# Masks transposed by DMA instead of TensorE, in a four-layer graph kernel on one core

## Chip, cores and metric

One NeuronCore of one Trainium2 chip. The metric is device time in microseconds (us) of one execution of the whole program. A difference under about 0.5% is not told from no change here.

## What is computed

x is 8192 x 128 (f32); adj is 8192 x 8192 (int32 zeros and ones, symmetric, ones on the diagonal, under 1% ones). Four layers, each added to x and layer-normalised:

```python
x = _layernorm(x + _L0_gnn_ref(x, adj, L0_gnn_W, L0_gnn_attn_src, L0_gnn_attn_dst), axis=-1)  # 4-head attention over neighbours
x = _layernorm(x + _L1_gnn_ref(x, adj), axis=-1)                                              # maximum over neighbours
x = _layernorm(x + _L2_gnn_ref(adj, x, L2_gnn_attn), axis=-1)                                 # 1-head attention
x = _layernorm(x + _L3_gnn_ref(x, L3_gnn_W, L3_gnn_a, adj, 8192), axis=-1)                    # attention, small weights dropped,
                                                                                              # times the number of valid neighbours
```

## The kernel before

P is 128, T = N/P = 64 tiles, CT is 8 tiles, CW = CT*P = 1024 rows make a chunk, NC = 8 chunks. The program is a row of phases with a barrier of all engines behind each: `operands0`, `read_and_sum0`, `finish0`, `parts1`, `maxima1`, `finish1`, `attend` (t2), `finish2`, `attend` (t3, called gated), `finish3`.

**operands0** makes the right-hand sides of layer 0: for each of the 64 column tiles, three bf16 parts of 264 values each (4 heads x 2 x 33), written to DRAM as `rhs0`.

**read_and_sum0** does two jobs at once. Job one, `adjacency`: adj is read in pieces of 128 x 1024 (`raw`, 512 KB). ScalarE turns each piece into `neg` (0 where there is an edge, -2^100 where there is none; bf16, 8 instructions of 128 x 128 each with a row sum into `here`), SyncE stores it to DRAM as `negn`; TensorE transposes its eight 128 x 128 blocks into a PSUM bank (`turn`), ScalarE turns the bank into a 0/1 mask (`show`), SyncE stores it as `maskT`, the transposed mask, in blocks. Job two, `chunk`: for each chunk of 1024 rows and each column tile j (a step, 64 in a chunk, 512 in all), SyncE brings the transposed mask of two steps (`columns`, 512 KB, four buffers), VectorE makes `m1` (four `scalar_tensor_tensor`, one a head, L447, two buffers), and TensorE multiplies mask (L492) and m1 (L496) blocks by R, the whole of `rhs0` held in SBUF, into seven PSUM banks (with places in them for the eighth tile). The adjacency of chunk 0 goes ahead of all sums; that of chunk c+1 is interleaved with the sums of chunk c (`pieces`). The VectorE, TensorE and ScalarE programs are a loop over the chunks whose body is a whole chunk written out (64 steps); the last chunk is written out by itself. At the end of a chunk TensorE closes its banks (L504), ScalarE copies them to `st` (`collect`), TensorE opens them again (L485), and SyncE loads the next `negs` (row scores, one buffer, L394) once VectorE has finished with the old ones. VectorE also keeps `full`, maxima of neighbour counts by tile and by pair of tiles (`tallied`), which `parts1` turns into loop bounds.

**maxima1** (layer 1) goes over 256 pairs of column tiles: SyncE brings 512 KB of `maskT` (L764, four buffers), TensorE counts prefixes (L792), and then loops over ranks with one-hot products (L801), VectorE selects (L868) and takes maxima (L877). Its loops are hardware loops with short bodies.

**attend** is written out, not looped: VectorE makes scores from `negn` (L1133), merges (L1142) and, when gated, drops small weights (L1148); ScalarE takes exponentials; TensorE transposes the weights (L1241), and multiplies (L1257). When gated, TensorE also counts valid neighbours from `maskT`: 512 groups, each a 256 KB load (`column_mask`, L1087, two buffers) and eight matmuls of one column (`neighbours`, L1271).

All DMAs but the stores of sums are issued by SyncE, in program order: where SyncE waits for one, all that stands behind waits too.

## Time and profile before

| | us |
|---|---|
| median of 3 runs | 11714.61 (11707.44 to 11748.36) |
| the profiled execution: its own time | 11731.86 |
| its span, first to last instruction | 11730.1 |
| `read_and_sum0`: first load to last store | 175.9 to 3312.7 |
| of it, the first multiply of VectorE (L447) | 435.3 |
| `maxima1`: first mask load to last count | 3572.5 to 7881 |
| `attend` t3: first and last column mask load | 9778.6 to 11577.3 |

Busy time is the union of an engine's instructions, so one instruction's duration can be longer than the distance to the next. The names of DMA rows are out<-in. "issue" as a releaser means that the engine waited for nothing that the profile shows.

### The profile page before, as it was taken

Reading aid. Unit: us, or ns where it says so; the run is one execution under the profiler, and the core shown is the slowest. Engines: PE = TensorE matmul, PEld = TensorE weight load, DVE = VectorE, ACT = ScalarE, POOL = GpSimd, SP = SyncE. Lnnn points to the kernel's source line nnn. Section 1 sums busy time; section 2 is a strip of 40 time slices with the busy share of each in tenths; the row PEclk is TensorE's granted clock in tenths of the full one; section 3 lists DMA queues with packets and bytes.
Section 4 is the critical chain, followed back from the end, with each engine's and each line's share of the span. In section 5 each row is a group of like instructions: output and inputs, shape, how many; then the busy total and the mean of one; then the engine's idle time right before and its main releaser. Section 6 shows DMA issues by size and latency. Waiting matters only on the chain. (4 is left out here: it accounts for less than half of the span.)

```text
span 11730.1 us, 321051 instructions
## 1 busy us (share of the span) xinstructions
PE 9769.3 (83%) x114024; PEld 7283.6 (62%) x114424; DVE 9915.8 (85%) x10989; ACT 5223.2 (45%) x11905; POOL 3.2 (0%) x6
## 2 busy tenths in 40 slices
PE   2588888888927999999999999983999955888884
PEld 1588888888823444444444444433999955888884
DVE  3488888888967888888888888878999968999997
ACT  3755655556001111111111111113999946888883
POOL 0000000000000000000000000000000000000000
PEclk6799999999968999999999999996999977999997
DMA  5876777777232111111111111112333324444443
GB/s 201 276 243 234 254 241 241 244 241 248 91 106 76 32 30 30 32 30 32 30 30 32 30 32 32 32 54 109 100 100 100 100 69 163 153 151 151 153 151 119
DMA packets 979630, 1400.81 MB, mean 119 GB/s; under 512 B 52930, under 2 KB 639298, under 8 KB 975684
## 3 DMA queue, kind: packets, MB, share of 16 engines
q1 hardware_dynamic: 951876, 1364.77, 35.6%
q10 hardware_dynamic: 26752, 21.47, 0.6%
q8 instruction: 777, 12.73, 0.4%
q14 instruction: 225, 1.84, 0.0%
HBM read 1050.45 MB, written 335.58 MB: 118 GB/s over the span
## 5 line engine op out<-in xcount | busy, mean ns | idle before, releaser
L801 PE MATMUL p_rowv<-p_hot,p_parts 128*128 x16529 | 3886.8, 382 | 124.3 <-DVE p_hot L868 14.6
L801 PEld LDWEIGHTS p_rowv<-p_hot,p_parts 128*128 x16920 | 1653.7, 98 | 2300.6 <-issue 689.9
L877 DVE TENSOR_TENSOR p_best<-p_rowv,p_best x2050 | 2507.5, 1223 | 442.6 <-PE p_rowv L801 370.1
L447 DVE SCALAR_TENSOR_TENSOR p_s_m<-p_s_negs,p_s_d,p_s_mask 128x1024 bf16<-128x1024 f32 x2048 | 2472.3, 1279 | 388.5 <-PE p_s_acc L496 293.0
L496 PE MATMUL p_s_acc<-p_s_R,p_s_m 128*128 128x66 bf16 x49152 | 2194.2, 194 | 152.5 <-issue 152.2
L855 ACT CAST p_order<-p_count 128x512 bf16<-128x512 f32 x1032 | 579.3, 587 | 3836.8 <-PE p_count L792 3836.8
L1257 PE MATMUL p_acc<-p_vals,p_wT 128*128 128x128 f32 x16384 | 2042.4, 279 | 0.2
L496 PEld LDWEIGHTS p_s_acc<-p_s_R,p_s_m 128*128 128x128 bf16 x49152 | 1895.1, 98 | 174.4 <-issue 173.7
L1257 PEld LDWEIGHTS p_acc<-p_vals,p_wT 128*128 128x128 f32 x16384 | 1951.6, 195 | 5.5 <-ACT p_wT L1205 3.8
L492 PE MATMUL p_s_acc<-p_s_R,p_s_mask 128*128 128x132 bf16 (+1 forms) x13824 | 1423.2, 217 | 106.2 <-DVE p_s_m L447 56.7
L868 DVE TENSOR_SCALAR p_hot<-p_order,p_turn 128x1024 bf16 x2820 | 1310.4, 480 | 237.7 <-issue 214.3
L534 ACT ACTIVATE p_s_neg<-p_s_raw 128x128 bf16<-128x128 int32 x4096 | 1205.3, 309 | 165.3 <-DMA p_s_raw<-in_adj 127.4
L1241 PE MATMUL p_pT<-p_ident,p_v 128*128 128x128 f32 x8192 | 1103.1, 279 | 134.9 <-DVE p_v L1148 71.6
L1133 DVE CUSTOM_DVE_ANT_0 p_v<-p_dall,p_neg 128x2048 f32<-128x2048 f32 x512 | 1170.3, 2286 | 20.2 <-DMA p_neg<-negn 19.9
L1142 DVE SCALAR_TENSOR_TENSOR p_v<-p_v,p_low 128x2048 f32<-128x2048 f32 x512 | 1170.1, 2285 | 14.0 <-ACT p_v L1198 14.0
L1195 ACT ACTIVATE p_low<-p_v,p_off 128x2048 f32<-128x2048 f32 x512 | 1028.1, 2008 | 120.5 <-DVE p_off L1117 100.5
L1198 ACT ACTIVATE p_v<-p_v,p_off 128x2048 f32<-128x2048 f32 x512 | 1027.0, 2006 | 16.7
L1241 PEld LDWEIGHTS p_pT<-p_ident,p_v 128*128 128x128 f32 x8192 | 916.1, 142 | 145.9 <-issue 144.9
L1205 ACT COPY p_wT<-p_pT 128x1024 f32<-128x1024 f32 x896 | 882.8, 1006 | 243.2 <-PE p_acc L1257 208.1
L546 ACT ACTIVATE p_s_maskt<-p_s_bank 128x1024 bf16<-128x1024 bf16 x512 | 528.5, 1032 | 886.2 <-PE p_s_bank L479 885.9
L492 PEld LDWEIGHTS p_s_acc<-p_s_R,p_s_mask 128*128 128x128 bf16 x13824 | 828.3, 98 | 121.7 <-DVE p_s_m L447 73.5
L534 ACT ACTIVATION_READ_ACCUMULATOR p_s_neg<-p_s_raw 128x1 f32 x4096 | 817.3, 202 | 0.0
(201 smaller groups left out, 3451.5 us busy)
## 6 DMA issues: line engine op xcount, KB each, us to landing
p_s_raw<-in_adj SPq DMA_DIRECT2D x512, 512.0 KB, 6.1
p_neg<-negn SPq DMA_DIRECT2D x512, 512.0 KB, 4.0
p_mask<-maskT SPq DMA_DIRECT2D x258, 512.0 KB, 4.0
negn<-p_s_neg SPq DMA_DIRECT2D x512, 256.0 KB, 5.9
maskT<-p_s_maskt SPq DMA_DIRECT2D x512, 256.0 KB, 4.7
p_s_mask<-maskT SPq DMA_DIRECT2D x256, 512.0 KB, 4.5
p_mT<-maskT SPq DMA_DIRECT2D x512, 256.0 KB, 4.4
p_s_negs<-rows SPq DMA_DIRECT2D x8, 2048.0 KB, 9.8
```

What stands on the lines that cost most here:

```text
L447: last = nc.vector.scalar_tensor_tensor(m1[:, j % 2, hd].rearrange("p (t c) -> p t c", c=P), negs[:, hd].rearrange("p (t c) -> p t c", c=P ...
L492: nc.tensor.matmul(where.rearrange("p (h c) -> p h c", c=HW), mask[:, i, t, k], R[:, j, part, hs, 1], start=False, stop=False, skip_group_ ...
L496: last = nc.tensor.matmul(place(t, hd), m1[:, k, hd, t * P:(t + 1) * P], R[:, j, part, hd].rearrange("p u c -> p (u c)"), start=False, sto ...
L534: last = nc.scalar.activation(neg[:, r, b * P:(b + 1) * P], raw[:, r, b * P:(b + 1) * P], ACT.Copy, bias=NEG, scale=-NEG, accum_out=here[: ...
L801: last = nc.tensor.matmul(rowv[:, bass.ds(s % ROWS, 1), h].rearrange("p a c -> p (a c)"), parts[:, part, bass.ds(pair * 2 + side, 1)].rear ...
L868: return nc.vector.tensor_scalar(hot[:, side, bass.ds(s % RING, 1)].rearrange("p a c -> p (a c)"), order[:, k, side], turn[:, bass.ds(rank ...
L877: nc.vector.tensor_tensor(cols_, rowv[:, bass.ds((s + ROWS - LAG) % ROWS, 1)].rearrange("p a h c -> p (a h c)"), cols_, ALU.max).then_inc( ...
L1133: nc.vector.tensor_tensor_reduce(out=v[:, n % VS], in0=dall[:, q * QW:(q + 1) * QW], in1=neg[:, n % NS], scale=1.0, scalar=4 * NEG, op0=AL ...
L1142: nc.vector.scalar_tensor_tensor(v[:, n % VS], v[:, n % VS], 0.0, low[:, n % 2], ALU.max, ALU.max, accum_out=zpart[:, t, q:q + 1]).then_in ...
L1195: nc.scalar.activation(low[:, n % 2], v[:, n % VS], ACT.Exp, bias=off[:, 1, t:t + 1], scale=SLOPE).then_inc(high_ok, 1)
L1241: last = nc.tensor.transpose(pT[:, g % PS, b * P:(b + 1) * P], v[:, n % VS, c:c + P], ident[:])
L1257: last = nc.tensor.matmul(acc[:, t % 2, :P], wT[:, g % WS, b * P:(b + 1) * P], vals[:, j], start=False, stop=j == T - 1, skip_group_check= ...
```

## The change

The natural (not transposed) 0/1 mask `maskn` is stored beside `negn`, and every reader of `maskT` takes its part by a transposing DMA (`dma_start_transpose`) of 1024 rows x 128 columns of `maskn`, 256 KB each: one for each step of `read_and_sum0`, two for each pair of `maxima1`, one for each group of `attend` t3. `turn`, `show`, the stores of `maskT` and ScalarE's row sums go. Adj is read in pieces of 128 x 2048 (1 MB, 32 a chunk), and ScalarE makes `one` and `neg` from each in one instruction apiece; 36 pieces go ahead of the first sums, the others are stored one every second step. R is not held: each step loads its 128 x 856 of `rhs0`, which has 64 more columns, ones in column j of tile j, so that a further matmul per tile counts neighbours on TensorE. `negs` has two buffers. TensorE and VectorE loop over 4 steps (16 iterations a chunk); the chunks are written out. The sums have eight banks. In t3 each count goes into a column of its own, and `finish3` adds the 64 up.

```diff
-        RING = 4
-        SPREAD = T - 4
-        R = sb("s_R", [P, T, 3, HEADS, 2, HW], BF16)
+        PIECE = N // 4
+        NPC = CT * 4
+        LEAD = 4
+        RING = 4
+        STEPS = 4
+        NI = T // STEPS
+        FIRST = NPC + LEAD
+        negs = sb("s_negs", [P, 2, HEADS, CW], F32)
+        rhs = sb("s_rhs", [P, STEPS, R0W], BF16)
+        mask = sb("s_mask", [P, STEPS, CW], BF16)
...
+            def store(q):
+                sp.wait_ge(cast_ok, q * 2 + 2)
+                sp.dma_start(part_of(maskn, q), one[:, q % RING]).then_inc(one_st[q % RING], 16)
+                sp.dma_start(part_of(negn, q), neg[:, q % RING]).then_inc(neg_st[q % RING], 16)
+            def step(g):
+                ch, j = divmod(g, T)
+                r = g % STEPS
+                if g >= STEPS:
+                    sp.wait_ge(m1_used, 2 + g - STEPS + 1)
...
+                sp.dma_start_transpose(mask[:, r], maskn_rows[ch * CW:(ch + 1) * CW, j * P:(j + 1) * P]
+                                       ).then_inc(mask_in[r], 16)
+                sp.dma_start(rhs[:, r], rhs0[:, j]).then_inc(rhs_in[r], 16)
...
+            for ch in range(NC):
                 for j in range(T):
+                    q = piece_at(ch, j)
+                    if ch * T + j + STEPS - 1 < NC * T:
+                        step(ch * T + j + STEPS - 1)
+                    if q is not None:
+                        if q + RING - 1 < ALL:
+                            load(q + RING - 1)
+                        store(q)
...
+                with dve.Fori(0, NI) as i:
+                    for k in range(STEPS):
+                        dve.wait_ge(mask_in[k], (ch * NI + i + 1) * 16)
+                        dve.wait_ge(m1_used, ch * T + i * STEPS + k + 1)
+                        for hd in range(HEADS):
+                            last = nc.vector.scalar_tensor_tensor(
+                                m1[:, k % 2, hd], negs[:, ch % 2, hd],
+                                hd_cols[:, bass.ds(i * STEPS + k, 1), hd:hd + 1].rearrange("p a c -> p (a c)"),
+                                mask[:, k], ALU.is_lt, ALU.mult)
+                        last.then_inc(m1_ready, 1)
...
+                with pe.Fori(0, NI) as i:
+                    for k in range(STEPS):
+                        pe.wait_ge(rhs_in[k], (ch * NI + i + 1) * 16)
+                        pe.wait_ge(m1_ready, ch * T + i * STEPS + k + 1)
+                        for t in range(CT):
+                            tile = slice(t * P, (t + 1) * P)
+                            nc.tensor.matmul(acc[:, t, U0W:U0W + T], mask[:, k, tile], rhs[:, k, RW:], start=False,
+                                             stop=False, skip_group_check=True)
...
+            def cast_one(r):
+                nc.scalar.copy(one[:, r], raw[:, r]).then_inc(cast_ok, 1)
+            def cast_neg(r):
+                nc.scalar.activation(neg[:, r], raw[:, r], ACT.Copy, bias=NEG, scale=-NEG).then_inc(cast_ok, 1)
@@ maxima1
-                sp.dma_start(mask[:, q % RING].rearrange("p t b c -> p t (b c)"),
-                             maskT[ch * CT:(ch + 1) * CT, :, 2 * pr:2 * pr + 2, :].rearrange("t p b c -> p t (b c)")
-                             ).then_inc(mask_in[q % RING], 16)
+                for b in range(2):
+                    sp.dma_start_transpose(mask[:, q % RING, b],
+                                           maskn_rows[ch * CW:(ch + 1) * CW, (2 * pr + b) * P:(2 * pr + b + 1) * P]
+                                           ).then_inc(mask_in[q % RING], 16)
@@ attend
-                    sp.dma_start(mT[:, g % 2], maskT[t, :, u * GBK:(u + 1) * GBK, :]).then_inc(maskt_in[g % 2], 16)
+                    sp.dma_start_transpose(mT[:, g % 2].rearrange("p b c -> p (b c)"),
+                                           maskn_rows[u * GBK * P:(u + 1) * GBK * P, t * P:(t + 1) * P]
+                                           ).then_inc(maskt_in[g % 2], 16)
...
-                        last = nc.tensor.matmul(acc[:, t % 2, P:P + 1], mT[:, g % 2, b], maskv[:, j],
-                                                start=False, stop=j == T - 1, skip_group_check=True)
+                        last = nc.tensor.matmul(acc[:, t % 2, P + j:P + j + 1], mT[:, g % 2, b], maskv[:, t],
+                                                start=False, stop=True, skip_group_check=True)
@@ finish3
+            sp.dma_start(near[:], sums[:, :, P:P + T + 1].rearrange("t p c -> p t c")).then_inc(loaded, 16)
...
+            link(nc.vector.tensor_reduce(stat[:, 0], near[:, :, :T].rearrange("p t n -> p n t"), AX.X, ALU.add))
```

## Rows read from the trace of the kernel before

**Rows 1.** The page: span, and busy time of each engine

```profile
span 11730.1 us, 321051 instructions
PE 9769.3 (83%) x114024; PEld 7283.6 (62%) x114424; DVE 9915.8 (85%) x10989; ACT 5223.2 (45%) x11905; POOL 3.2 (0%) x6
```

**Rows 2.** One line's instructions, L394: a chunk's first load of scores, first and last start

```profile
L394 SPq DMA_DIRECT2D p_s_negs<-rows x8: 359/360/1576, 423.2 to 2985.8; - x8
```

**Rows 3.** Busy by stretch: startup, one interleaved chunk, the last chunk, t3

```profile
240.00:300.00 60.00, 18.60 (x149) 14.36 (x150) 0.90 (x4) 60.00 (x314) 0.00 (x0) 0.50 0.95 324
800.00:1166.00 366.00, 326.05 (x8398) 318.90 (x8398) 311.60 (x272) 215.37 (x1091) 0.00 (x0) 0.96 0.71 241
2995.00:3310.00 315.00, 294.15 (x7886) 283.78 (x7886) 306.31 (x256) 1.09 (x5) 0.00 (x0) 0.99 0.19 57
9778.00:11584.00 1806.00, 1586.71 (x16431) 1537.14 (x16431) 1763.33 (x1813) 1469.67 (x1012) 0.00 (x0) 0.97 0.48 149
```

**Rows 4.** Waits between 800 and 1166 us: who for whom, us, times, longest

```profile
DVE p_s_m L447 <- PE p_s_acc L496: 45.8, 28, 3.8
...
PE p_s_acc L496 <- issue: 22.1, 19, 2.3
...
DVE p_s_m L447 <- DMA p_s_negs<-rows: 10.0, 1, 10.0
...
PE p_s_acc L492 <- issue: 6.5, 7, 2.2
PE p_s_acc L485 <- issue: 5.1, 1, 5.1
```

**Rows 5.** Timeline of TensorE in the last chunk: start, us, engine, line

```profile
3102.81 0.34 PE L492 MATMUL p_s_acc<-p_s_R,p_s_mask 128*128 128x132 bf16 x3
...
3102.99 0.52 PE L496 MATMUL p_s_acc<-p_s_R,p_s_m 128*128 128x66 bf16 x12
...
3103.35 0.34 PE L492 MATMUL p_s_acc<-p_s_R,p_s_mask 128*128 128x132 bf16 x3
```

**Rows 6.** Timeline of TensorE in a chunk that is interleaved: one `turn`

```profile
2408.58 0.61 PE L479 MATMUL p_s_bank<-p_s_identb,p_s_neg 128*128 128x128 bf16 x8
2409.03 0.34 PE L492 MATMUL p_s_acc<-p_s_R,p_s_mask 128*128 128x132 bf16 x3
```

**Rows 7.** DMA queues between 800 and 1166 us: packets, MB, share of 16 engines

```profile
q1 hardware_dynamic: 60463, 85.24, 68.3%
...
q8 instruction: 67, 1.10, 1.2%
```

**Rows 8.** All DMA queues between 4000 and 5000 us, in `maxima1`

```profile
q1 hardware_dynamic: 62400, 31.46, 11.0%
q14 instruction: 2, 0.02, 0.0%
```

**Rows 9.** DMA queue of SyncE between 8200 and 9300 us, in t2 (negn in 4 KB rows)

```profile
q1 hardware_dynamic: 28963, 105.44, 31.1%
```

**Rows 10.** DMA issues on the page: KB each, us to landing

```profile
p_mask<-maskT SPq DMA_DIRECT2D x258, 512.0 KB, 4.0
...
p_mT<-maskT SPq DMA_DIRECT2D x512, 256.0 KB, 4.4
```

**Rows 11.** Groups of instructions: count, busy us, mean ns of one, idle before

```profile
L552 ACT COPY p_s_st<-p_s_acc 128x396 f32<-128x396 f32 x56 | 22.8, 520 | 451.3 <-PE p_s_acc L504 451.3
```

**Rows 12.** More of them: ScalarE on 2048 columns, VectorE on 8192

```profile
L1195 ACT ACTIVATE p_low<-p_v,p_off 128x2048 f32<-128x2048 f32 x512 | 1028.1, 2008 | 120.5 <-DVE p_off L1117 100.5 <-DVE p_v L1142 19.8
...
L1350 DVE TENSOR_REDUCE p_h_stat<-p_h_h 128x64 f32<-128x8192 f32 x1 | 8.7, 8686 | 0.0
```

**Rows 13.** Mask loads of `maxima1` and t3 by line, first and last start

```profile
L1087 SPq DMA_DIRECT2D p_mT<-maskT x512: 319/430/1867, 9778.6 to 11577.3; - x171
L764 SPq DMA_DIRECT2D p_mask<-maskT x258: 359/360/10783, 3572.5 to 7816.2; - x129
```

More of the change, by code:

```diff
@@ L388, in begin @@
-            def begin(ch):
-                for r in range(RING):
-                    sp.wait_ge(maskt_st[r], (ch + 1) * (NPC // RING) * 16)
-                for i in range(RING - 1):
-                    columns(ch, i)
-                sp.wait_ge(chunk_cmp, ch + 1)
-                sp.dma_start(negs[:], rows[0:HEADS, ch * CW:(ch + 1) * CW].partition_broadcast(P)).then_inc(negs_in, 16)
-            def chunk(ch, more):
-                begin(ch)
-                for j in range(T):
-                    i = j // 2 + RING - 1
-                    if j % 2 == 0 and i < T // 2:
-                        columns(ch, i)
-                    if more:
-                        if j == 0:
-                            for p in range(RING - 1):
-                                load(ch + 1, p)
-                        for p in pieces(j):
-                            adjacency(ch + 1, p)
-                if more:
-                    store_mask(ch + 1, NPC - 1)
@@ L411, in _, with load @@
[L411 to L421 removed]
+            def load(q):
+                if q >= RING:
+                    sp.wait_ge(cast_ok, (q - RING + 1) * 2)
+                sp.dma_start(raw[:, q % RING], part_of(adj_t, q)).then_inc(raw_in[q % RING], 16)
@@ new lines, in scores @@
+            def scores(ch):
+                if ch >= 2:
+                    sp.wait_ge(chunk_cmp, ch - 1)
+                sp.dma_start(negs[:, ch % 2], rows[0:HEADS, ch * CW:(ch + 1) * CW].partition_broadcast(P)
+                             ).then_inc(negs_in[ch % 2], 16)
+            for q in range(RING - 1):
+                load(q)
+            sp.dma_start(hd_cols[:], d0_cols).then_inc(loaded, 16)
+            scores(0)
+            for q in range(FIRST):
+                load(q + RING - 1)
+                store(q)
@@ new lines, in _ @@
+            for g in range(STEPS - 1):
+                step(g)
+            for ch in range(NC):
+                for j in range(T):
+                    q = piece_at(ch, j)
[3 more added lines that the diff above has]
+                        if q + RING - 1 < ALL:
+                            load(q + RING - 1)
+                        store(q)
+                    if j == 2 * STEPS and ch + 1 < NC:
+                        scores(ch + 1)
@@ new lines, in _ @@
+            nc.vector.memset(zero[:], 0.0).then_inc(zero_ok, 1)
+            dve.wait_ge(loaded, 16)
+            for ch in range(NC):
+                dve.wait_ge(negs_in[ch % 2], (ch // 2 + 1) * 16)
+                with dve.Fori(0, NI) as i:
[8 more added lines that the diff above has]
+                        last.then_inc(m1_ready, 1)
@@ L456, in chunk @@
                 dve.wait_ge(m1_ready, (ch + 1) * T)
                 dve.sem_inc(chunk_cmp, 1)
-            nc.vector.memset(zero[:], 0.0).then_inc(zero_ok, 1)
-            nc.vector.memset(full[:], NEG * 2 * P)
-            dve.wait_ge(loaded, 48)
-            nc.vector.tensor_copy(identb[:], ident[:]).then_inc(ident_ok, 1)
-            dve.wait_ge(ident_ok, 1)
-            dve.sem_inc(chunk_cmp, 1)
-            for t in range(CT):
-                tallied(0, t)
-            with dve.Fori(0, NC - 1) as ch:
-                chunk(ch, True)
@@ L469, in _ @@
-            chunk(NC - 1, False)
+                if ch:
+                    tallied(ch - 1)
+            tallied(NC - 1)
         @blk.tensor
         def _(pe):
-            def turn(c, p):
-                r = p % RING
-                pe.wait_ge(cast_ok, c * NPC + p + 1)
-                if p or not isinstance(c, int):
-                    pe.wait_ge(shown, c * NPC + p)
-                for b in range(PB):
-                    last = nc.tensor.transpose(bank[:, b], neg[:, r, b * P:(b + 1) * P], identb[:])
-                last.then_inc(turned, 1)
@@ L560, in chunk @@
-            def chunk(ch, more):
-                if more:
-                    for j in range(T):
-                        for p in pieces(j):
-                            cast(ch + 1, p)
-                            if p >= 1:
-                                show(ch + 1, p - 1)
-                    show(ch + 1, NPC - 1)
-                collect(ch)
-            act.sem_inc(acc_copied, 2)
-            act.sem_inc(st_out, 16)
-            for p in range(NPC):
-                cast(0, p)
-                if p >= 1:
-                    show(0, p - 1)
@@ L582, in build @@
+            act.wait_ge(st_out, 16 * NC)
     phase(read_and_sum0)
```

305 lines of the change are left out of this document (110 added, 195 removed).

## Prediction

> **What bounds the kernel now.** I read the page first [rows 1]: VectorE is 85% busy, TensorE 83%. Such a mean hides what bounds each stage, so I cut it by stage [rows 3]: DMA is at 0.71 in read_and_sum0, where the change has all its parts, and lower in the two later phases that get a transposing DMA each.
>
> Chunks start 366 us apart: (2985.8 - 423.2) / 7 [rows 2]; the last, without adjacency, takes about 317. In it VectorE is 306.3 of 315 us busy with 256 instructions [rows 3]: 1.197 us each, 4.79 a step of four. The timeline has TensorE's prices [rows 5]: it does one tile (3 matmuls of 132 columns in 0.18 us, 12 of 66 in 0.36) in 0.54 us, a step of eight in 4.33. So 64 steps of VectorE are 306 us: that is the floor. In an interleaved chunk a `turn` adds 0.45 us [rows 6], 4.78 a step, as much as VectorE; m1 has two buffers, so no TensorE stall can be absorbed. The waits of such a chunk [rows 4]: VectorE idles 45.8 us for TensorE and 10.0 for the scores; TensorE idles 22.1 + 6.5 + 5.1 = 34 us for "issue". What is issue? The instruction queue fetches 67 blocks, 1.10 MB a chunk [rows 7]; 131 matmuls and as many weight loads in 64 steps are 16,768 instructions, 65 B each, so the written-out chunk is fetched anew each time, beside data DMAs at 0.71 of the engines [rows 3]. The 5.1 us is the jump back to the chunk's start. 306 + 46 + 10 = 362 of 366: VectorE, held up by TensorE's fetches and the boundary.
>
> **The change, part by part.** *TensorE's work a step.* A tile now has a matmul of 64 columns (0.03 us, the price of 66), 3 of 132 and 12 of 66: 0.57 us, 4.56 a step instead of 4.78. VectorE's four stay at 1.197: same elements and types. The ring of two m1 buffers closes in 4.79 + 4.56 and two semaphore hops, against 2 x 4.79: 0.23 is left for the hops, just enough (before, with 4.78 of TensorE, it was not: 306 + 46). The waits and addresses now come from registers after such a wait; bounds 0 (hidden behind a 1.2 us instruction) and 0.1 a step (all in the ring). I take 0.02: 4.81 x 64 = 308 us.
>
> *TensorE's fetches.* The loop body is 4 x 256 = 1024 instructions, at 65 B 67 KB. In maxima1, whose loop body over four pairs is 112 matmuls and 112 loads (15 KB), q8 fetches nothing in 1000 us [rows 8]: a short body stays. A body of 1.10 MB doesn't [rows 7]. 67 KB is nearer to the first (4.5 times, against 16). I take it as kept: the 34 us go. If not, see the rivals. The Trainium skill (Runtime: NRT & Kernel Launch, Instruction fetch mechanics) gives TensorE 128 KiB, 2048 instructions, by which the body stays; but it also says that a taken branch whose target isn't in the current 2-page window forces a fetch, which would speak against this loop. No row decides between 15 KB and 1.10 MB.
>
> *The boundary.* Scores have two buffers: the 10 us wait goes. TensorE closes, ScalarE copies eight banks (one of 396 columns is 0.52 us [rows 11]; of 460, at most 0.6, 4.8 in all), TensorE opens: about 5 us idle, plus `tallied`, under 2 us on VectorE and beside it. A chunk bound by the engines is 308 + 6 = 314 us.
>
> *DMA.* This is what could take its place. Packet prices: 62,400 packets of 504 B in 11.0% of 16,000 engine-us are 28.2 ns each [rows 8]; 28,963 of 3,640 B in 31.1% of 17,600 are 189 ns [rows 9]; a line through both is 2.3 ns + 0.0513 ns per B. Before: 68.3% of 366 = 250 us on q1 [rows 7], of which mask reads, 32 x 1040 x 28.2 ns / 16 = 59, so 191 for 69 MB of adj, stores and scores. After: the same traffic, in rows twice as long, 191; R, 64 x 128 packets of 1,712 B (90 ns) / 16 = 46; sums 4; transposes 64 x 1024 rows of 256 B: 15.5 ns each by the line, 64 us; if a short row costs as much as one of 504 B, 115. Sum 305 to 356, against 314 for the engines. Before's startup ran at 0.95 of the engines and 324 GB/s [rows 3], so such loads are sustained. That a transpose costs more than a plain read of the same rows no row excludes; I take 1.3 times the lower value, 83: 324 us, and 8 more for transfers that don't overlap at boundaries. A chunk: 332, a gain of 34. In seven chunks -238; the last has no adjacency, 314 instead of 317: -3.
>
> The Trainium skill (DMA: Bandwidth & Descriptors, Latency and other measured facts) has 261 GB/s for such a transposing DMA; 16.8 MB a chunk would be 64 us, and the chunk 314 us, bound by the engines: seven times 18 us less than forecast.
>
> *ScalarE.* 16 casts with row sums and a `show` become 2 instructions of 2048 columns a 1 MB piece, 2.0 us each [rows 12]: 32 x 4.0 = 128 us a chunk, from 215 [rows 3]. Not on the path: nothing.
>
> *Startup.* Before, from 176 us on, 33.6 MB of adj read, as much stored, and R's 13 MB: 80 MB; first multiply at 435. Now 36 pieces of 2.1 MB = 75.5 MB and no R: at 324 GB/s 233 us, ScalarE 36 x 4.0 = 145 beside. First multiply at about 415: -20.
>
> *SyncE's order.* step(g) waits until step g-4 is used, two steps (9.6 us) before VectorE needs it; in between stands up to one load and two stores, 2.1 MB, 6 us at 340 GB/s. Landing unhindered takes 4.0 us [rows 10]. It fits, closely; it is part of the 8 us.
>
> *maxima1.* Two transposes a pair of 16.5 us, (7816.2 - 3572.5) / 257 [rows 13], issued two pairs ahead, DMA at 11% [rows 8]: up to some 30 us of landing are hidden. 0.
>
> *t3.* VectorE is the bound: 1763 of 1806 us [rows 3]; two groups take 7.04 us, (11577.3 - 9778.6) / 511 x 2 [rows 13]. A buffer is loaded after its matmuls: 0.43 issue + 4.4 landing [rows 10] + 0.35 matmuls = 5.2 of 7.04. A transpose has 1024 packets; p_mask's 1024 packets landed in 4.0 us [rows 10]. So landing 4.4 to 5.5, under 6.2, where it begins to bind. `collect` copies 63 more columns 64 times, at 8.7 us for 8192 [rows 12] 0.07 each: +4.
>
> *Ends.* finish3: a reduction of 4096 elements, half of 8.7 us [rows 12], and 8192 packets of 260 B, 15.6 ns each over 16 engines, 8 us: +12. operands0: a store of 128 B pieces beside the load of x: 0; if it delays the end, 5.
>
> **Sum.** 11731.9 - 238 - 3 - 20 + 4 + 12 = 11487, against the profiled execution, which was 17 above the median of the runs: 11470 as a median. Its own range: chunks at 314 give 11350, at 350 11600.
>
> **Rivals.** *A, the transpose is dear (slower).* Let it take t us of all 16 engines; a chunk of DMA is 241 + 64 t (191 + 46 + 4). It reaches 366 at t = 1.95, against 0.99 by packets. At t = 3 a chunk is 433, seven times +67; in t3 a pair of groups needs 1.6 + 6 us of DMA against 7.04, about +150: near 12,350. For it: the transposed side is written in many short pieces, and no row shows one; against: nothing in the trace. The trace has no price for this operation at all, so 0.25. The Trainium skill (VectorE: DVE Perf Modes, The three transpose paths) has 1309 ns for one 128 x 128 block; if eight queued up, a step would be 10.5 us. That is beyond the range and has 0.03 of the 0.25.
>
> *B, the loop is fetched anew each iteration (slower).* Each of 16 iterations pays the jump, 5.1 us [rows 4], and the streaming stalls of 29 us stay: a chunk of 308 + 82 + 29 + 6 = 425 at worst, 396 without streaming. Eight chunks at 396: 7 x 30 + 79 - 20 + 16 = +285: 12,000. 0.10.
>
> *C, t3 binds on the landing (slower or less gain).* Two groups take L + 0.8; at L = 8, 8.8 instead of 7.04, x 256 = +450, net 11,920. For it: SyncE issues both masks behind the row mask's wait; against: light load, 0.48. 0.06.
>
> *D, DMA and engines get into each other's way:* the deadline of 9.6 us is missed often, chunks stay near 360: 11,690. 0.09.
>
> *Forecast:* 0.50. By the cases, with 0.5% (about what a measurement of this kernel can tell from no change) as the bound: faster takes the forecast and the better parts of C and D, 0.55; same, the rest of D, 0.08; slower 0.37. The range takes in all but the cheapest outcomes under 11,340 and the dear end of A.
>
> **What would show it.** Chunk distance 332; "issue" near 0 on TensorE and q8 under 10 blocks a chunk (else B); waits of VectorE for the mask's DMA (A, D), DMA share about 0.95; first multiply near 415; t3's L1133 span unchanged at 7.04 us (else C); maxima1 unchanged. The prediction is wrong if a transpose takes over 2 us of the engines.

## The result, and the profile after

The changed kernel takes 11611.7 us (median of 4 runs, 11604.3 to 11615.0) against 11718.8 us for the kernel before on the same chip (4 runs): ratio 0.9904, 95% interval 0.9885 to 0.9923. It is 107 us faster, where 245 were forecast. The profiled execution's span is 11613.1 us, 117 less than before [rows 1].

From the page: the span, busy time of each engine, and the queue that fetches instructions (q8) over the whole run.

```profile
span 11613.1 us, 311107 instructions
...
PE 9631.1 (83%) x112903; PEld 7125.5 (61%) x112904; DVE 9907.0 (85%) x10884; ACT 4463.7 (38%) x3673; POOL 3.1 (0%) x6
...
q8 instruction: 270, 4.42, 0.2%
```

Three lines by source line, each with its first and last start: the matmul that opens the banks of a chunk (L449), VectorE's multiply (L431) and what it sat idle for, ScalarE's copies of the sums (L511).

```profile
L449 PE MATMUL p_s_acc<-p_s_zero x64: 357/367/592, 179.1 to 2861.6; 128*128 128x460 bf16 x64
```

```profile
L431 DVE SCALAR_TENSOR_TENSOR p_s_m<-p_s_negs,p_s_d,p_s_mask x2048: 1273/1280/1287, 383.7 to 3171.5; 128x1024 bf16<-128x1024 f32 x187
...
  DMA p_s_mask<-maskn: 440.7, 181
  PE p_s_acc L465: 64.6, 65
```

```profile
L511 ACT COPY p_s_st<-p_s_acc x64: 542/582/630, 738.6 to 3180.9; 128x460 f32<-128x460 f32 x64
```

The same opening and the same copies in the kernel before; its first multiply starts at 435.3.

```profile
L485 PE MATMUL p_s_acc<-p_s_zero x56: 358/590/593, 417.1 to 2997.5; 128*128 128x462 bf16 x56
...
L552 ACT COPY p_s_st<-p_s_acc x56: 489/519/557, 795.4 to 3311.4; 128x396 f32<-128x396 f32 x56
```

From these comes the measure that all runs below are told by: the distance of chunks, (last opening - first multiply) / 7 = (2861.6 - 383.7) / 7 = 354.0 us, against (2997.5 - 435.3) / 7 = 366.0 before and a forecast of 332. The ledger to the last copy of the sums, between the same points of both kernels: first multiply 435.3 to 383.7, -51.6; seven chunks, -84.3; last chunk, 2861.6 to 3180.9 = 319.3 against 2997.5 to 3311.4 = 313.9, +5.4; together -130.5. Behind it the lines of `maxima1` start 131 and 129 us earlier than [rows 13] (first and last), so that phase is unchanged; the phases between it and t3 take 7 us less; t3's mask loads span 1801.0 us against 1798.7; what follows t3 is 17 us longer.

Busy time by stretch, the columns of [rows 3]: startup, one interleaved chunk, the last chunk.

```profile
240.00:300.00 60.00, 0.00 (x0) 0.00 (x0) 0.00 (x0) 44.46 (x24) 0.00 (x0) 0.50 1.02 419
800.00:1166.00 366.00, 315.96 (x8403) 305.65 (x8399) 316.40 (x264) 124.39 (x74) 0.00 (x0) 0.99 1.07 288
2995.00:3150.00 155.00, 148.61 (x4023) 144.88 (x4024) 151.47 (x126) 0.00 (x0) 0.00 (x0) 1.00 0.43 97
```

The waits of that chunk, as in [rows 4]: who for whom, us, times, longest.

```profile
DVE p_s_m L431 <- DMA p_s_mask<-maskn: 42.5, 28, 8.3
...
DVE p_s_m L431 <- PE p_s_acc L465: 6.7, 5, 2.8
...
PE p_s_acc L465 <- issue: 3.4, 3, 1.2
```

Its DMA queues, which answer to [rows 7], and the issues of the transposing DMA (median us to landing).

```profile
q1 hardware_dynamic: 94149, 103.58, 106.0%
...
q8 instruction: 4, 0.07, 0.1%
...
p_s_mask<-maskn SPq DMA_TRANSPOSE x67, 9.2
```

The 45.8 us of VectorE's idle time behind TensorE and the 10.0 behind the scores are gone, as forecast. In their place stand 42.5 us of waiting for the transposed mask. The DMA engines went from 0.71 to 1.07 of their time (the times of packets are added up, so a share above 1 means that they overlap; it does not say how much more would go through), and the mask, which lands in about 3 us when the queue is quiet (see the last section), takes 9.2 here, against 9.6 of room. The longest of the 28 waits, 8.3 us, is one that every chunk has (5.9 to 9.2 us, some 70 us after its start): it stands behind the load of 2 MB of scores, after which the next transposing DMA holds SyncE for 10.6 us. So a second buffer took away the wait for the scores, and their load still costs a wait for the mask. In the last chunk, with no adjacency, VectorE is 98% busy again.

The queue of SyncE over one pair of steps, from the timeline (start, duration, instruction), shows the same from the issuing side: it has hardly a gap, because a transposing DMA now holds the queue for 3 to 4 us. Its shortest time in the run is 1.16. One pair of steps takes SyncE 10.8 us (996.51 to 1007.30), where VectorE's eight multiplies need 9.6.

```profile
996.51 3.69 SPq L373 DMA_TRANSPOSE p_s_mask<-maskn  x1
1000.25 0.58 SPq L375 DMA_DIRECT2D p_s_rhs<-rhs  x1
1000.87 0.43 SPq L358 DMA_DIRECT2D p_s_raw<-in_adj  x1
1001.35 0.43 SPq L362 DMA_DIRECT2D maskn<-p_s_one  x1
1001.82 0.43 SPq L363 DMA_DIRECT2D negn<-p_s_neg  x1
1002.30 3.13 SPq L373 DMA_TRANSPOSE p_s_mask<-maskn  x1
1005.47 1.79 SPq L375 DMA_DIRECT2D p_s_rhs<-rhs  x1
```

### The profile page after: what moved, and what is told of

It reads as the page before. It is cut to its first block and busy times, and to the rows that moved or that the text cites. A ratio compares the mean times of both kernels' runs of the same rounds, so it can differ in the third digit from the quotient of the medians.

```text
span 11613.1 us, 311107 instructions
## 1 busy us (share of the span) xinstructions
PE 9631.1 (83%) x112903; PEld 7125.5 (61%) x112904; DVE 9907.0 (85%) x10884; ACT 4463.7 (38%) x3673; POOL 3.1 (0%) x6
## 5 line engine op out<-in xcount | busy, mean ns | idle before, releaser
L431 DVE SCALAR_TENSOR_TENSOR p_s_m<-p_s_negs,p_s_d,p_s_mask 128x1024 bf16<-128x1024 f32 x2048 | 2473.6, 1279 | 507.6 <-DMA p_s_mask<-maskn 440.7
L465 PE MATMUL p_s_acc<-p_s_rhs,p_s_m 128*128 128x66 bf16 x49152 | 2153.8, 193 | 23.9 <-issue 23.8
L465 PEld LDWEIGHTS p_s_acc<-p_s_rhs,p_s_m 128*128 128x128 bf16 x49152 | 1880.7, 97 | 26.1 <-issue 26.1
L460 PE MATMUL p_s_acc<-p_s_rhs,p_s_mask 128*128 128x132 bf16 x12288 | 1407.9, 222 | 1.3 <-issue 1.3
L456 PE MATMUL p_s_acc<-p_s_rhs,p_s_mask 128*128 128x64 bf16 x4096 | 789.6, 193 | 503.5 <-DVE p_s_m L431 488.5
L481 ACT CAST p_s_one<-p_s_raw 128x2048 bf16<-128x2048 int32 x256 | 485.8, 1898 | 1593.5 <-DMA p_s_raw<-in_adj 1589.3
L460 PEld LDWEIGHTS p_s_acc<-p_s_rhs,p_s_mask 128*128 128x128 bf16 x12288 | 763.6, 97 | 2.7 <-issue 2.7
L456 PEld LDWEIGHTS p_s_acc<-p_s_rhs,p_s_mask 128*128 128x128 bf16 x4096 | 400.2, 98 | 561.1 <-DVE p_s_m L431 558.2
```

Of the source, the lines that this page charges most:

```text
L431: last = nc.vector.scalar_tensor_tensor(m1[:, k % 2, hd], negs[:, ch % 2, hd], hd_cols[:, bass.ds(i * STEPS + k, 1), hd:hd + 1].rearrange( ...
L456: nc.tensor.matmul(acc[:, t, U0W:U0W + T], mask[:, k, tile], rhs[:, k, RW:], start=False, stop=False, skip_group_check=True)
L460: nc.tensor.matmul(acc[:, t, W2:U0W].rearrange("p (h c) -> p h c", c=HW), mask[:, k, tile], both[:, :, 1], start=False, stop=False, skip_g ...
L465: last = nc.tensor.matmul(acc[:, t, hd * 2 * HW:(hd + 1) * 2 * HW], m1[:, k % 2, hd, tile], rhs[:, k, lo:lo + 2 * HW], start=False, stop=F ...
```

## The experiments

The theory at the start: a chunk is late for the DMA side; the 22 us over the forecast are masks that land after their room. Its versions differ in why: too many bytes, the price of transposing, SyncE's queue, bursts of 2.1 MB between two transposes, too few buffers. The rival: the loop on TensorE costs what it saves. All ratios are to the kernel before, on the same chip. Distances of chunks are worked out as above; GB/s and the landing of the mask are those of 800 to 1166 us.

**Less volume.** R's part is loaded once a buffer and not again, so that layer 0 is summed over four blocks of R; `maxima1`, whose bounds depend on these sums, is shorter, and only the chunks are compared.

```diff
-                sp.dma_start(rhs[:, r], rhs0[:, j]).then_inc(rhs_in[r], 16)
+                if g < STEPS:
+                    sp.dma_start(rhs[:, r], rhs0[:, j]).then_inc(rhs_in[r], 16)
...
-                        pe.wait_ge(rhs_in[k], (ch * NI + i + 1) * 16)
+                        pe.wait_ge(rhs_in[k], 16)
```

> Leaves out the streaming of rhs0 in read_and_sum0: each of the four buffers is loaded once and used for all steps, so the sums of layer 0 are those of other tiles. Changed kernel: chunks about 355 us apart, total 11612. Theory 'volume' (the DMA engines are full, a chunk lasts as long as its transfers): 14 MB a chunk less, about 50 us of engine time, so the chunk falls to VectorE's 314 and the total by about 280, to 11330. Theory 'queue' (SyncE's own instructions set the pace): two or three of its 10.5 us of two steps go, total about 11400. Theory 'lookahead' (four mask buffers are too few for a landing of 9 us): landing falls by 1 to 2 us, total about 11450.

Ratio 0.8868 (not comparable); chunks 330.7 us apart. The mask's waits in the chunk fall from 42.5 to 6.7 us: 13.7 MB less give 23 us, half of what they would by the forecast's packet price (46). That is no price of the bytes, for two reasons: in the middle of a chunk no mask is late any more, so the engines' own pace cuts the gain off, and with the bytes SyncE loses 64 instructions a chunk, 0.58 us each. Bytes and queue went together here.

**Another queue.** The loads of adj and both stores are issued by ScalarE.

```diff
-                    if q is not None:
-                        if q + RING - 1 < ALL:
-                            load(q + RING - 1)
-                        store(q)
...
+            def piece(q):
+                if q + RING - 1 < ALL:
+                    load(q + RING - 1)
...
+                act.wait_ge(cast_ok, q * 2 + 1)
+                act.dma_start(part_of(maskn, q), one[:, q % RING]).then_inc(one_st[q % RING], 16)
...
+                    if ch or q >= FIRST + 2:
+                        act.wait_ge(m1_used, 2 + ch * T + 2 * (q - FIRST - ch * NPC) - 1)
+                    piece(q)
```

> The loads of adj and the stores of one and neg are issued by ScalarE instead of SyncE, which keeps the transposes and rhs. Volume: nothing changes, within 20 us of 11612. Queue: SyncE has 4 us of instructions a step at most and no longer waits behind loads; chunks fall toward 314, total about 11350. Lookahead: within 50 us of 11612.

0.9883 (0.9866 to 0.9899), chunks 355.2 in the profiled execution, which was 41 us slower than the median of this kernel's runs. The transposes hold SyncE for 1.33 us (median) in place of 3.7, and SyncE has 202 us between 800 and 1166 to spare. By the chunk nothing is gained, but the same stretch in the middle of a chunk shows another thing. First the changed kernel, then this one (columns as in [rows 3]), each with VectorE's waits; the last line is SyncE's.

```profile
840.00:1076.00 236.00, 209.01 (x5659) 203.59 (x5657) 212.90 (x177) 77.95 (x42) 0.00 (x0) 1.00 1.07 285
...
DVE p_s_m L431 <- DMA p_s_mask<-maskn: 22.4, 21, 1.4
```

```profile
840.00:1076.00 236.00, 227.00 (x6150) 221.22 (x6146) 231.97 (x193) 89.09 (x48) 0.00 (x0) 1.00 1.07 307
...
DVE p_s_m L411 <- PE p_s_acc L445: 4.0, 24, 0.2
...
SPq L363 <- PE p_s_acc L445: 138.5, 48, 3.5
```

With the loads and stores out of SyncE's queue VectorE waits for no mask here, and a pair of steps takes 9.8 us in place of 10.7: 314 us for 64 steps. The bytes are the same and so is the share of the DMA engines, 1.07, so the engines did not stand in the way of that pace. What the middle gains, the first 115 us of a chunk lose: 211 us of mask waits (412.0, less 200.8 before the first multiply) stand almost all there. The largest between 800 and 1166 us comes when the scores are loaded:

```profile
1137.43 0.44 SPq L370 DMA_DIRECT2D p_s_negs<-rows  x1
1139.98 9.65 SPq L363 DMA_TRANSPOSE p_s_mask<-maskn  x1
...
1162.40 4.87 DVE L411 SCALAR_TENSOR_TENSOR p_s_m<-p_s_negs,p_s_d,p_s_mask 128x1024 bf16<-128x1024 f32 x4 [12.37 <-DMA p_s_mask<-maskn]
```

So the late masks in the middle of a chunk come from what shares a queue with the transposes, or from when it is issued: the run changes both, since ScalarE issues its loads at the pace of TensorE's steps. They do not come from the number of bytes.

**More buffers.** Eight buffers of mask and R, eight steps in the loop.

```diff
-        STEPS = 4
+        STEPS = 8
...
```

> Eight mask and rhs buffers instead of four, and loops of eight steps (TensorE's body is then 2048 instructions and 133 KB). Volume: no gain, within 20 us of 11612. Queue: no gain. Lookahead: chunks fall to 314, total 11330. If the longer body no longer stays in TensorE's instruction memory: q8 fetches over 60 blocks a chunk, and 8 jumps of 5 us a chunk are added, total 11900 under volume.

1.0432 (1.0409 to 1.0455), chunks 437.1. The whole-run queue of instructions and VectorE's groups:

```profile
q8 instruction: 850, 13.93, 0.5%
```

```profile
L431 DVE SCALAR_TENSOR_TENSOR p_s_m<-p_s_negs,p_s_d,p_s_mask 128x1024 bf16<-128x1024 f32 x2048 | 2481.2, 1280 | 1109.1 <-PE p_s_acc L465 902.6 <-DMA p_s_mask<-maskn 204.3 <-issue 0.2
```

The mask's waits are gone but for the one at startup (204 us), and the doubled loop body, 2048 instructions and about 133 KB, is fetched anew: 850 blocks against 270. This is the mechanism of the forecast's rival B, reached by a body twice as long, and it costs more than that rival's sum, which for 8 jumps a chunk is 308 + 41 + 29 + 6 = 384. So the run says nothing on what deeper buffers alone would give.

**The loop.** TensorE's chunk written out, everything else as in the changed kernel.

```diff
-                with pe.Fori(0, NI) as i:
+                for i in range(NI):
```

> TensorE's loop over 4 steps written out (64 steps a chunk), all else as changed. The loop stays in instruction memory: then the written-out program fetches some 66 blocks a chunk again and TensorE idles about 30 us a chunk for issue; where the DMA already holds chunks at 354 us, part of that is hidden: chunks 360 to 380, total 11660 to 11800. If the loop bought nothing: 11612 within 20.

1.0166 (1.0145 to 1.0186), chunks 394.2, 63 blocks fetched in the window against 4. Taken by itself the loop is worth 276 us of the total (11887.7 - 11611.7), more than the whole change gains: without it the changed kernel would be slower than the one before.

**The price of transposing.** The same 1024 rows of 256 B by a plain DMA, so that the blocks are not transposed and layer 0's mask is another.

```diff
-                sp.dma_start_transpose(mask[:, r], maskn_rows[ch * CW:(ch + 1) * CW, j * P:(j + 1) * P]
...
+                sp.dma_start(mask[:, r].rearrange("p (t c) -> p t c", c=P),
+                             maskn[ch * CT:(ch + 1) * CT, :, j * P:(j + 1) * P].rearrange("t p c -> p t c")
...
```

> In read_and_sum0 the transposing DMA becomes a plain one that reads the same 1024 rows of 256 B into the same buffer, blocks not transposed (so the mask of layer 0 is wrong in its blocks). If a transpose costs more than its reads once other transfers run beside it (about 2.0 us of all engines instead of 1.27): chunks fall to about 314, total about 11330. If it costs what its packets cost: chunks fall by under 10 us, total 11540 to 11612. Queue: SyncE's instruction falls from 3.7 us to 0.4, total about 11350.

0.9794 (0.9778 to 0.9811), chunks 336.4, 302 GB/s: reading instead of transposing takes 17.6 us off a chunk. SyncE is idle here for 27 us in the middle of a chunk, and in the changed kernel it is not, so the run doesn't say how much of it is the DMA engines' price and how much the queue's.

**Fewer transposes.** Blocks whose rows are stored already are read plainly in rows of 2 KB, since adj is symmetric in these inputs.

```diff
+                if j < CT * (ch + 1):
+                    sp.dma_start(mask[:, r], maskn[j, :, ch * CW:(ch + 1) * CW]).then_inc(mask_in[r], 16)
+                else:
...
```

> In layer 0 the mask of a step whose rows are already stored (column tile j below 8 x (chunk + 1)) is read by a plain DMA of maskn's rows j, 128 rows of 2 KB, which is the same mask since adj is symmetric; the others are transposed as before: half of the steps of chunks 0 to 6, all of the last. Volume: 32 transposes of 1.3 to 2.0 us of engine time become reads of 0.7: 20 to 40 us a chunk less on average, down to the engines' 330: chunks average 335 to 340, total about 11490. Queue (SyncE's transposing instruction of 3.7 us): the same direction. Lookahead alone: 11550.

0.9836 (0.982 to 0.9852), chunks 339.7.

**More volume.** Each step loads its 214 KB of R a second time, into a buffer that nobody reads.

```diff
                 sp.dma_start(rhs[:, r], rhs0[:, j]).then_inc(rhs_in[r], 16)
+                if g >= STEPS:
+                    sp.wait_ge(rhs2_in[r], g // STEPS * 16)
+                sp.dma_start(rhs2[:, r], rhs0[:, j]).then_inc(rhs2_in[r], 16)
```

> Each step loads its 214 KB of rhs0 a second time, into a buffer that nobody reads. Volume (DMA engines full): 14 MB a chunk more at the price of rows of 1.7 KB, 46 to 52 us, so chunks go from 354 to 400 to 406 and the total to 11612 + 7 x 49 = 11950; the last chunk has room and stays at 319. Lookahead (the landing is late, but the engines have room): landing grows by about 1 us, chunks 354 to 375, total under 11760.

1.0053 (1.0037 to 1.007), chunks 376.6 (+22.6), at 308 GB/s. So the engines can move more than the 288 GB/s of the changed kernel. The second copy also gives SyncE 64 more instructions a chunk, and its queue has no gap here either.

**Half pieces.** Adj in pieces of 128 x 1024, one a step, in rings of 8: the same bytes.

```diff
-        PIECE = N // 4
...
+        PIECE = N // 8
...
-            q = FIRST + ch * NPC + j // 2
...
+            q = FIRST + ch * NPC + j
...
```

> Pieces of 128 x 1024 instead of 128 x 2048, one every step instead of one every second, eight buffers: the same bytes, bursts of 1 MB instead of 2 MB ahead of a transpose, rows of 4 and 2 KB instead of 8 and 4. Volume: no gain, or 5 us a chunk slower for shorter rows: 11612 to 11660. Lookahead (a transpose lands late because it stands behind a burst of 2 MB): mask landing falls from 9.4 by about 2 us and chunks to 335 to 345, total 11500. In either case the startup may grow by the ScalarE's fixed cost, 72 x 2 shorter instructions, still under its DMA.

11426.1 us, 0.9761 (0.9745 to 0.9778), chunks 327.7. The stretch of 800 to 1166 us, and VectorE's idle time of the whole run:

```profile
800.00:1166.00 366.00, 344.79 (x9252) 333.64 (x9250) 352.01 (x293) 147.22 (x153) 0.00 (x0) 1.00 1.12 313
```

```profile
  DMA p_s_mask<-maskn: 225.9, 8
```

VectorE waits for the mask 8 times in place of 181: once before the first multiply (204.6 us of the 225.9), and once a chunk behind the load of scores. That pointed to the bursts. The next runs were made against that reading, and it fell.

**Half pieces with the second copy of R, and half pieces with the symmetric reads** (the diffs above, together).

> Pieces of 128x1024, one a step, as in the run of half pieces (chunks 327.7 us apart, 313 GB/s), and a second copy of R's 214 KB a step into a buffer that nobody reads: 13.7 MB more a chunk. If with short bursts the 16 DMA engines are not what sets the chunk, it is near the engines' floor and stays at 328 to 332, the kernel near 11430 to 11460. If they are full at 313 GB/s, the extra bytes come on top: 13.7 MB / 313 GB/s = 44 us, chunks at 372, kernel near 11735. With whole pieces the same bytes cost 22.6 us a chunk; a cost as large or larger here says that the DMA engines have no room left behind the half pieces, and that the short bursts, not spare bytes, made the gain.

0.9938 (0.9921 to 0.9954), chunks 361.3 (+33.6) at 320 GB/s. SyncE, idle for 68 us in the middle of a chunk of half pieces, has no gap here, so the run doesn't tell the price of the bytes from that of the 64 more instructions in its queue. It does show that 313 GB/s was no limit of the engines.

> Half pieces, one each step, and for the mask blocks of the rows that are already stored, plain reads of 2 KB rows in place of transposing ones (adj is symmetric in the inputs, which this uses). Alone, the first gave chunks at 327.7 us and the second 339.7 against 354.0. If both remove the same wait (a mask that lands after its 9.6 us), the second adds little to the first: chunks at 320 to 327, kernel 11380 to 11425. If their gains were independent (26.3 and 14.3 us a chunk), chunks would come to 313 and the kernel to 11320. The floor of VectorE is 308 plus about 11 us at a chunk's start.

11403.9 us, 0.9725 (0.9708 to 0.9741), chunks 324.4: the quickest of all. The gains don't add up (3.3 us more, not 14.3), since the engines' own chunk is near: 319 us in the last one.

**Is it the burst?** Whole pieces with the stores one step later; and half pieces, two of them together at every even step.

```diff
                     if q is not None:
                         if q + RING - 1 < ALL:
                             load(q + RING - 1)
+                    q = piece_at(ch, j - 1) if j else None
+                    if q is not None:
                         store(q)
```

```diff
...
-                    if q is not None:
+                    for q in ([q, q + 1] if q is not None and j % 2 == 0 else []):
```

> Pieces of 128x2048 as in the changed kernel (same transfers, same sizes, same count), but a piece's load is issued at the even step and its two stores one step later, so that the 2.1 MB that SyncE puts between two transposes of every second step become 1.0 MB between any two. If it is the burst that makes transposes land after their 9.6 us, most of the 26 us a chunk that half pieces gave come back: chunks at 328 to 338, kernel 11430 to 11500. If half pieces were quick for their size (shorter rows, shorter ScalarE instructions, a finer ring), nothing changes here: chunks at 354, kernel 11610.

0.9801 (0.9784 to 0.9817), chunks 337.0, 302 GB/s: 17 of the 26 us, with the mask landing as late as before (9.3) but never more than 2.3 us too late.

> The counterpart: pieces of 128x1024 and rings of 8 as in the run of half pieces, but two of them are issued together at every even step, 2.1 MB between two transposes again. If the burst is the cause, the gain of the half pieces goes: chunks at 345 to 355 against 327.7, kernel 11550 to 11610. If the size of the pieces is, chunks stay at 328 and the kernel at 11430.

0.9756 (0.974 to 0.9772), chunks 327.9. With 2.1 MB between two transposes again, nothing of the gain is lost. The burst by itself is not the cause, though with whole pieces it matters.

**Is it the length of the rows, or the size of a transfer?** A piece of two row tiles by 1024 columns (rows of 4 and 2 KB), of four by 512; then whole rows in transfers of 64 partitions; then whole pieces with two DMAs of half the columns for the loads, for the stores, and for both.

```diff
+            w, g, c = PIECE // 2, q // 8, q % 8
+            return a[g * 2:(g + 1) * 2, :, c * w:(c + 1) * w].rearrange("t p c -> p t c")
...
```

```diff
+                for b in (0, 64):
+                    sp.dma_start(raw[b:b + 64, q % RING], part_of(adj_t, q)[b:b + 64]).then_inc(raw_in[q % RING], 16)
...
```

```diff
+                for b in (0, PIECE // 2):
+                    sp.dma_start(raw[:, q % RING, b:b + PIECE // 2], part_of(adj_t, q)[:, b:b + PIECE // 2]
+                                 ).then_inc(raw_in[q % RING], 16)
...
```

> A piece is two row tiles by 1024 columns in place of one by 2048: the same bytes, transfers, issues and ScalarE instructions as in the changed kernel, only that each row in DRAM is 4 KB of adj and 2 KB of a store, half as long. If a transposing transfer, 1024 packets of 248 B, takes turns with the packets of the other transfers and so waits for long ones, its landing falls from 9.2 us towards the 5.8 of half pieces, chunks come to about 328 to 335, the kernel to 11430 to 11480. If it is the size of a transfer or of ScalarE's instructions, chunks stay at 350 to 354 and the kernel at 11600.

> The same with four row tiles by 512 columns: rows of 2 KB and 1 KB. If packet length sets the landing of the transposes: 5 us or less and chunks at 322 to 330, unless the shorter packets cost the engines more than they give (23,000 more packets a chunk at about 2.3 ns over 16 engines are 3 us). If not, chunks at 350 to 354.

> Whole pieces and whole rows (8 KB and 4 KB), but each load and each store is issued as two DMAs of 64 partitions: transfers half as large, packets as long as in the changed kernel, twice as many issues. If packet length is the cause: nothing gained, chunks at 350 to 358, kernel 11600 to 11640. If the size of a transfer is: chunks near 328, kernel near 11430.

> Whole pieces; each load of adj is two DMAs of 1024 columns (4 KB rows), the stores stay at 4 KB rows: no packet over 4 KB. If the long packets of 8 KB are what the transposes wait behind, most of the gain of short rows appears: chunks at 330 to 337, kernel 11440 to 11500. If the stores are, chunks stay at 350 to 354.

> The loads stay at 8 KB rows, each store is two DMAs of 2 KB rows. If the stores' rows are the cause: chunks at 330 to 337, kernel 11440 to 11500; if the loads' 8 KB packets are: no gain, or a loss for the 64 more issues and 8,192 more packets a chunk: chunks at 352 to 360, kernel 11600 to 11660.

> Whole pieces of one row tile by 2048 columns; the load is two DMAs of 4 KB rows and each store two of 2 KB rows, in the order load, load, store, store, store, store. Packets are those of the half pieces in pairs (327.9 us a chunk). If both rows have to be short: chunks at 328 to 335, kernel 11430 to 11480. If the length of the rows is not the cause, the two losses add up: chunks at 360 to 368, kernel 11650 to 11710, and what the quick kernels share is something else.

The table has the kernels that move exactly the bytes of the changed one, with all of its transposes, and have its loop. "Transfers" is the loads' size, the stores' is half of it; "rows" are the loads' and the stores'. The last two columns are for the middle of the third chunk, from 100 us after its start to 20 us before its end (208 to 268 us): the gaps over 0.2 us between SyncE's instructions in the timeline, added up, and VectorE's waits for the mask.

| kernel | transfers | rows, KB | median us | ratio (95%) | chunk us | GB/s | mask lands, us | SyncE idle, us | late masks, us |
|---|---|---|---|---|---|---|---|---|---|
| changed kernel | 1 MB | 8, 4 | 11611.7 | 0.9904 (0.9885, 0.9923) | 354.0 | 288 | 9.2 | 0.3 | 23.6 |
| loads and stores by ScalarE | 1 MB | 8, 4 | 11580.4 | 0.9883 (0.9866, 0.9899) | 355.2 | 299 | 7.1 | 121.7 | 3.6 |
| stores a step later | 1 MB | 8, 4 | 11485.1 | 0.9801 (0.9784, 0.9817) | 337.0 | 302 | 9.3 | 0.8 | 9.3 |
| half pieces | 0.5 MB | 4, 2 | 11426.1 | 0.9761 (0.9745, 0.9778) | 327.7 | 313 | 5.8 | 67.7 | 0 |
| half pieces in pairs | 0.5 MB | 4, 2 | 11431.0 | 0.9756 (0.974, 0.9772) | 327.9 | 310 | 5.6 | 21.4 | 0 |
| two row tiles | 1 MB | 4, 2 | 11438.3 | 0.9763 (0.9745, 0.978) | 328.7 | 309 | 6.5 | 67.3 | 0 |
| four row tiles | 1 MB | 2, 1 | 11573.1 | 0.9875 (0.9858, 0.9891) | 348.0 | 289 | 8.5 | 0.3 | 16.2 |
| 64 partitions a DMA | 0.5 MB | 8, 4 | 11865.2 | 1.0122 (1.0104, 1.014) | 387.5 | 263 | 6.7 | 0.4 | 49.2 |
| loads in two | 0.5 MB (stores whole) | 4, 4 | 11643.9 | 0.9925 (0.9908, 0.9941) | 359.4 | 282 | 8.5 | 0.3 | 20.6 |
| stores in two | 1 MB (stores 0.25) | 8, 2 | 11678.7 | 0.9958 (0.9944, 0.9972) | 360.4 | 282 | 7.9 | 0.3 | 28.0 |
| both in two | 0.5 MB | 4, 2 | 11678.4 | 0.9971 (0.996, 0.9983) | 364.1 | 279 | 7.0 | 0.3 | 29.6 |

The first line below is the kernel of two row tiles, the second that with both in two; columns as in [rows 3].

```profile
800.00:1166.00 366.00, 344.52 (x9144) 333.62 (x9140) 347.85 (x290) 136.64 (x80) 0.00 (x0) 0.99 1.07 309
```

```profile
800.00:1166.00 366.00, 314.62 (x8305) 304.70 (x8303) 314.33 (x262) 125.10 (x74) 0.00 (x0) 0.98 1.10 279
```

Two row tiles alone, with the same transfers, issues and instructions, give 25 of the 26 us; I took this for the answer. The last run refutes it as an answer by rows: its packets are those of the half pieces in pairs, to and from the same places in DRAM, with as many issues, and it is 36 us a chunk slower. What it has apart from them is the order (load, load, and four stores, where the pairs go load, two stores, load, two stores), rings of 4 whole pieces in place of 8 half ones, and ScalarE's instructions, twice as long. The last two of these are the same in the quick kernel of two row tiles, so neither decides alone. Nor do row length, transfer size, bytes or the burst.

What is shown: with all loads and stores in SyncE's queue, the masks are late in the middle of a chunk in exactly the seven kernels in which SyncE has no gap there (0.3 to 0.8 us), and in none of the three in which it has (21 to 68 us). The median time for which a transposing DMA holds the queue over the seven interleaved chunks goes with it: 3.7 us in the changed kernel and 3.1 with both in two, against 1.2 for half pieces, 1.9 for pairs and 2.1 for two row tiles. The GB/s are no cause of their own: they are the bytes over the time that the chunk took, and rise when a wait goes, whatever made it go. Nor does the share of the DMA engines order the kernels: it is 1.07 in the changed kernel and with two row tiles, 1.12 for half pieces.

What stays open is what makes a transposing DMA hold the queue longer in one mix than in another, and so whether the full queue is the cause or shows transfers that are slow to be taken up. How loads and stores alternate, and which addresses are under way together, are the candidates, and no run separates them.

## Why the prediction missed, step by step

**The step that failed is *SyncE's order*, a part of the 8 us behind the DMA sum.** It priced 2.1 MB and one landing, and put the time for which SyncE issues the DMAs at nothing; no row of before has a transposing DMA. Even its own terms, 6 us of transfer and 4.0 of landing, make 10.0 against 9.6 of room, so "it fits, closely" didn't hold on paper. In the trace SyncE needs 10.8 us for a pair of steps, 6.8 of them (3.69 + 3.13) for its two transposing DMAs, and VectorE gets a pair every 10.7 us where it could do one in 9.6. With the loads and stores in another queue the same bytes kept up with 9.8 us a pair. The chunk came to 354.0 us, 22 more than forecast; times seven that is 154 us. It adds up from 319.3 us of the engines (the last chunk) and 33.7 us of late masks, (440.7 - 204.6) / 7, where 204.6 is the wait before the first multiply. Of these 33.7, 5.9 to 9.2 us stand behind the load of the scores, which the forecast had as bytes alone, and 19 to 24 in the middle of the chunk.

The landing of 4.0 us was that of a quiet queue; here it is 9.2. The sum of packet prices, 324 us, is not what failed: the transposes' own price was right in a quiet phase (120 of them take 15.2% of 16,000 us in `maxima1`, 1.27 us of all engines each; 1.3 forecast), and the quickest kernels move the same bytes in chunks of 328 us, with no mask late in the middle. Why the transposing DMAs hold the queue for 3.7 us in the changed kernel and for 1.2 to 2.1 in those stays open.

The other prices of the DMA sum were not measured alone. R's 13.7 MB were priced at 46 us; they took 23 off and put 23 on (34 with half pieces), each time with 64 of SyncE's instructions. Reading instead of transposing took 17.6 us off, near the 19 that lay between the two values (64 and 83), but the queue's part in it isn't known.

**Rival D** had the sign that came, the room of 9.6 us missed often, and had 0.09. It put chunks near 360 and the kernel at 11,690; it named no queue. Rival A fell: 1.27 us against a break-even of 1.95, and the eight blocks of one DMA land together in 3.6 us (median in `maxima1`), not in eight times 1.3. Rival C fell: t3's masks land in 4.7 us (median; 7.4 at most), and its span is 2.3 us longer, 4 forecast.

**TensorE's fetches: right.** "Issue" fell from 34 to 3.4 us, q8 from 67 blocks to 4 a chunk; written out again, the chunk is 40 us longer. Of the Trainium skill (Runtime: NRT & Kernel Launch, Instruction fetch mechanics) the capacity of 128 KiB agrees with both runs, 67 KB kept and 133 KB fetched anew. Its rule on taken branches outside a 2-page window did not show: 16 jumps a chunk go with 4 fetched blocks.

**Engines' work a step: right.** VectorE waits for TensorE 6.7 us in a chunk, where it was 45.8: the ring of two closes. The boundary was sized a little short: the last chunk, bound by the engines, was to take 314 us in place of 317, a gain of 3. Between the same points it took 313.9 before and takes 319.3 now, a loss of 5.4. The quickest interleaved one was 324.4.

**Startup: the size was off,** -51.6 against -20, because the old rate of 324 GB/s was taken for the DMA's. [rows 3] has ScalarE at 60.00 of 60 us there: it was the bound. With its two instructions of 2 us a piece (44.46 of 60 busy) the same engines read and write at 419 GB/s. The forecast also leaned on this rate for the chunk: one that ScalarE had set, of large loads and stores only, taken for a mix with 1047 packets of 248 B a step.

**maxima1, ends:** unchanged as forecast; +17 behind t3, 12 forecast. The transposing rate of the Trainium skill (DMA: Bandwidth & Descriptors, Latency and other measured facts), 261 GB/s, is above what the trace has: 256 KB in 1.27 us are 206 GB/s.

## What to carry to other kernels

When one queue issues transposing DMAs among large loads and stores, add up that queue's own time a step and set it against the engines' pace: here 10.8 us against 9.6, while the sum of the bytes would have fitted. A landing time from a quiet stretch is no measure for a buffer's room under load. Read a run by the parts of a stage and not by its length alone: with another queue the chunk was as long as before, because one wait had gone and another had come. GB/s are bytes over time, so a higher figure is no cause. Try two or three ways of cutting the same transfers, since here that alone took up to 26 us off a chunk. And before a rate is carried over from another stretch, look which engine set it there.

## What was not expected of the hardware

- The same loads and stores, with the same packets, go with chunks of 328 or of 364 us by order and rings (half pieces in pairs; both in two); rings of four whole pieces are in a quick kernel too. DMAs of 64 partitions are the slowest, 387.5.
- Shorter rows are not simply worse: 4 and 2 KB beat 8 and 4 by 25 us a chunk when nothing else changes, 2 and 1 KB lose 19 of it again.
- A transposing DMA of 1024 x 128 bf16 holds SyncE's queue at least 1.16 us; 3.7 (median) with the large loads and stores in the same queue, 1.33 with them in ScalarE's, at the same share of the DMA engines (1.07 between 840 and 1076 us); 10.6 right behind a load of 2 MB. A plain load or store of 0.5 to 1 MB needs 0.43 in the same place. It lands in 3.0 to 3.6 us (minimum and median) in `maxima1`, 9.2 in the changed kernel's chunk.
- A loop body of 1024 matmuls and weight loads stays with TensorE. One of 2048 does not: with eight buffers in place of four its chunk is 83 us longer.
